# The query stage of a four-layer kernel, taken in groups of four tiles

**Profiler page.** One profiled execution on the slowest core, in us unless ns is written; L12 is line 12 of the kernel. 1 busy time (PEld: TensorE's weight loads), 2 busy tenths in 40 slices (PEclk: granted clock), 3 DMA queues, 4 the chain that ended last, 5 costly groups with the idle time before them and its releaser, 6 DMA issues. The chain is left out here.

```text
span 3062.8 us, 59858 instructions
## 1 busy us (share of the span) xinstructions
PE 2859.5 (93%) x20910; PEld 2463.4 (80%) x20910; DVE 2139.5 (70%) x3314; ACT 1696.9 (55%) x3063; POOL 1652.1 (54%) x1795
## 2 busy tenths in 40 slices
PE   5999999998889957999999999999999999977999
PEld 3999999997546635888888888888888888866998
DVE  4888888886412263877777787777777778766554
ACT  2666666663212214667666666666666666652443
POOL 3888888885221104565555655566565565631322
PEclk8999999999889978999999999999999999997999
DMA  4554454453711121111101111011110111122000
GB/s 135 152 151 144 147 151 143 147 151 83 212 52 46 41 54 48 59 51 37 59 29 59 49 38 59 29 59 48 39 58 30 59 35 52 36 78 94 7 6 12
DMA packets 107280, 225.11 MB, mean 74 GB/s; under 512 B 32224, under 2 KB 80464, under 8 KB 102192
## 3 DMA queue, kind: packets, MB, share of 16 engines
q1 hardware_dynamic: 101888, 215.86, 23.2%
q0 software_dynamic: 3216, 8.29, 0.8%
q10 hardware_dynamic: 2112, 0.12, 0.1%
HBM read 193.24 MB, written 27.33 MB: 72 GB/s over the span
## 5 line engine op out<-in xcount | busy, mean ns | idle before, releaser
L1561 DVE TENSOR_TENSOR a_probT<-a_p,a_probT 125x448 fp32r<-125x448 f32 x768 | 459.2, 617 | 155.4 <-ACT a_probT L1494 152.3
L1494 ACT CAST a_probT<-a_p 125x448 fp32r<-125x448 f32 x768 | 396.2, 538 | 255.2 <-PE a_p L1678 250.9
L1555 DVE TENSOR_REDUCE a_mxs<-a_s 112x1 f32<-112x1500 f32 x256 | 439.8, 1718 | 96.2 <-PE a_s L1666 92.7
L1693 PE MATMUL a_o<-a_probT,a_val 125*64 125x224 f32 x3072 | 473.1, 277 | 1.7 <-DVE a_probT L1561 0.9
L1678 PE MATMUL a_p<-ident,a_prob 112*125 112x112 f32 x3072 | 438.6, 274 | 2.5 <-DVE a_probT L1561 2.3
L1678 PEld LDWEIGHTS a_p<-ident,a_prob 112*125 112x125 f32 x3072 | 387.7, 188 | 43.7 <-issue 26.7
L1487 ACT ACTIVATE a_prob<-a_s,a_mxs 112x1500 f32<-112x1500 f32 x256 | 389.8, 1523 | 15.6 <-DVE a_mxs L1555 14.5
L1693 PEld LDWEIGHTS a_o<-a_probT,a_val 125*64 125x64 f32 x3072 | 337.7, 136 | 38.0 <-issue 24.5
L442 POOL TENSOR_TENSOR l_rows_lo<-l_raw,l_rows_hi 125x512 fp32r<-125x512 f32 x192 | 273.1, 1422 | 106.0 <-ACT l_rows_hi L477 106.0
L1411 POOL TENSOR_TENSOR a_two<-a_picked 64x224 f32<-64x224 f32 x128 | 84.5, 660 | 432.9 <-DVE a_picked L1573 432.9
L445 POOL TENSOR_TENSOR l_phik_lo<-l_phif,l_phik_hi 125x512 fp32r<-125x512 f32 x192 | 297.7, 1550 | 11.9 <-ACT l_phik_hi L483 11.9
(11 more groups left out here) (304 smaller groups left out, 7349.3 us busy)
## 6 DMA issues: line engine op xcount, KB each, us to landing
l_rawT<-in_ctxT SPq DMA_DIRECT2D x32, 1500.0 KB, 6.2
a_rawT<-in_ctxT SPq DMA_DIRECT2D x32, 1500.0 KB, 6.2
l_raw<-in_ctx SPq DMA_DIRECT2D x32, 1344.0 KB
e_wall<-in_L_ffn_w_gate_up SPq DMA_DIRECT2D x8, 1024.0 KB, 14.0
W_hi<-w_out_hi SPq DMA_DIRECT2D x32, 192.0 KB, 2.4
W_lo<-w_out_lo SPq DMA_DIRECT2D x32, 192.0 KB, 2.4
l_raw<-in_ctx SPq DMA_DIRECT2D x32, 156.0 KB
e_xb<-sorted_x SPq DMA_DIRECT2D x35, 129.0 KB, 2.1
```

The costliest lines, as they stand in the source:

```text
L1494: act.copy(p_target(j, f, 0), p_source(i)).then_inc(p_hi[i], 1)
L1555: dve.tensor_reduce(mxs[:, j:j + 1], s_bank[0:TT, :, 0:GW], AX.XY, ALU.max, negate=True).then_inc(max_done, 1)
L1561: dve.tensor_tensor(p_target(j, f, 1), p_source(i), p_target(j, f, 0).bitcast(F32), ALU.subtract).then_inc(p_read[i], 1)
L1693: mm = pe.matmul(o_bank[0:2 * PW, at:at + 2 * TT], flat(val[:, ch, j, :, :]), flat(probT[j % 2][:, ch, :, :]), start=(ch == 0), stop=(ch = ...
```

**Timings so far.**

| what | value |
|---|---|
| time, median of 3 runs | 3070.75 us (3070.58 to 3070.97) |
| profiled execution, its own time | 3064.5 us |
| profiled execution, span of the core | 3062.8 us |
| mean granted TensorE clock | 0.97 |
| TensorE busy | 2859.5 us (93%) |
| VectorE busy | 2139.5 us (70%) |
| ScalarE busy | 1696.9 us (55%) |
| GpSimd busy | 1652.1 us (54%) |

**Computes.**

```python
def _layernorm(x, axis=-1, eps=1e-05):
    m = jnp.mean(x, axis=axis, keepdims=True)
    v = jnp.var(x, axis=axis, keepdims=True)
    return (x - m) / jnp.sqrt(v + eps)

def _qdq(x):
    s = jnp.maximum(jnp.max(jnp.abs(x), axis=-1, keepdims=True) / 127.0, 1e-08)
    return jnp.clip(jnp.round(x / s), -127.0, 127.0) * s

q = _qdq(_layernorm(x)) @ _qdq(wq).T + bq        # the stage "queries"
...
attn = softmax(einsum("bnhd,bmhd->bhnm", q, k) * scale)
```

**Change tried.** Inside `queries`, statistics, the power, the normalisation, the reduction and the two small operations on the scales are done for one group of four tiles at a time (QG = 4, NG = 4). VectorE takes the statistics of group g + 2 between the normalisation and the quantisation of group g. The passes of the quantisation wait tile by tile. TensorE makes the two results of a group right behind that group's turned pairs, so the order of results goes by groups, not by halves of the width; ScalarE's copies and evictions follow that order. `in_order`, which was there before, makes an engine wait for each instruction that it is given. The diff, cut:

```diff
 ...
+        tiles = lambda g: range(g * QG, (g + 1) * QG)
+        of = lambda t, g: t[:, g * QG:(g + 1) * QG]
 
         @block.gpsimd
         def _(pool):
-            norm_pool(pool, n)
+            pool.memset(half[:, :], -0.5).then_inc(half_set, 1)
+            pool.wait_ge(half_set, 1)
+            for g in range(NG):
+                pool.wait_ge(var_done, g + 1)
+                pool.tensor_tensor(of(rstd, g), of(var, g), of(half, g), ALU.pow).then_inc(rstd_done, 1)
 
         @block.vector
         def _(dve):
-            norm_vector(dve, n, K["x"], xn)
-            dve.wait_ge(n["xn_done"], NT)
-            fake_quant(dve, small, 0, xn[:, :, :], xn, am[:, :], sc[:, :], iv[:, :], NT)
+            step = in_order(dve, small)
+
+            def statistics(g):
+                for t in tiles(g):
+                    dve.bn_stats(out=stats[:, t, :], in_=K["x"][:, t, :]).then_inc(stats_done, 1)
+                for t in tiles(g):
+                    dve.wait_ge(stats_done, t + 1)
+                    dve.bn_aggr(out=mv[:, t, :], in_=stats[:, t, :]).then_inc(mv_done, 1)
+                dve.wait_ge(mv_done, QG * (g + 1))
+                dve.tensor_scalar(of(var, g), of(mv[:, :, 1], g), 1e-5, None, ALU.add).then_inc(var_done, 1)
+
+            def normed(g):
+
+                dve.wait_ge(rstd_done, g + 1)
+                for t in tiles(g):
+                    dve.tensor_scalar(xn[:, t, :], K["x"][:, t, :], mv[:, t, 0:1], rstd[:, t:t + 1],
+                                      ALU.subtract, ALU.mult).then_inc(xn_done, 1)
+
+            def quantise(g):
+                dve.wait_ge(xn_done, QG * (g + 1))
+                step(dve.tensor_reduce(of(am, g), xn[:, g * QG:(g + 1) * QG, :], AX.X, ALU.max, apply_absolute_value=True))
+                step(dve.tensor_scalar(of(sc, g), of(am, g), 1.0 / 127.0, 1e-8, ALU.mult, ALU.max))
+                step(dve.reciprocal(of(iv, g), of(sc, g)))
+                for t in tiles(g):
+                    dve.tensor_scalar(xn[:, t, :], xn[:, t, :], iv[:, t:t + 1], MAGIC, ALU.mult, ALU.add).then_inc(quant, 1)
+                for t in tiles(g):
+                    dve.wait_ge(quant, 3 * QG * g + t - g * QG + 1)
+                    dve.tensor_scalar(xn[:, t, :], xn[:, t, :], MAGIC, 127.0, ALU.subtract, ALU.min).then_inc(quant, 1)
+                for t in tiles(g):
+                    dve.wait_ge(quant, 3 * QG * g + QG + t - g * QG + 1)
+                    dve.tensor_scalar(xn[:, t, :], xn[:, t, :], -127.0, sc[:, t:t + 1], ALU.max, ALU.mult).then_inc(quant, 1)
+
+            statistics(0)
+            statistics(1)
+            for g in range(NG):
+                normed(g)
+                if g + 2 < NG:
+                    statistics(g + 2)
+                quantise(g)
 
         @block.scalar
         def _(act):
             act.mul(bq_scaled[:, :], K["bq"][:, :], SCALE).then_inc(bq_done, 1)
             act.wait_ge(bq_done, 1)
-            for g in range(NT // 2):
-                act.wait_ge(t_full, g + 1)
-                act.copy(xnT[:, :, g * 2 * TT:(g + 1) * 2 * TT],
-                         t_bank[g % 4][:, 0:TG].rearrange("p (k n) -> p k n", k=KC)).then_inc(t_read, 1)
-            for q in range(KC * NG):
-                k, g = divmod(q, NG)
+
+            def turned(h):
+                act.wait_ge(t_full, h + 1)
+                act.copy(xnT[:, :, h * 2 * TT:(h + 1) * 2 * TT],
+                         t_bank[h % 4][:, 0:TG].rearrange("p (k n) -> p k n", k=KC)).then_inc(t_read, 1)
+
+            def result(g, k):
+                q = KC * g + k
                 act.wait_ge(q_full, q + 1)
                 act.activation(K["qT"][:, k, g * TG:(g + 1) * TG], q_bank[q % 4][:, 0:TG], ACT.Identity,
                                bias=bq_scaled[:, k:k + 1], scale=SCALE).then_inc(q_read, 1)
 
+            for g in range(NG):
+                turned(2 * g)
+                turned(2 * g + 1)
+                for k in range(KC):
+                    result(g, k)
+
         @block.tensor
         def _(pe):
-            for g in range(NT // 2):
-                pe.wait_ge(small, quantised(2 * g + 1))
-                if g >= 4:
-                    pe.wait_ge(t_read, g - 3)
-                transpose_tiles(pe, t_bank[g % 4], xn, g, K["ident"]).then_inc(t_full, 1)
-            pe.wait_ge(t_read, NT // 2)
-            for q in range(KC * NG):
-                k, g = divmod(q, NG)
-                if q >= 4:
-                    pe.wait_ge(q_read, q - 3)
-                for i in range(KC):
-                    mm = pe.matmul(q_bank[q % 4][:, 0:TG], K["T_wq"][:, i, k * P:(k + 1) * P], xnT[:, i, g * TG:(g + 1) * TG],
-                                   start=(i == 0), stop=(i == KC - 1))
-                mm.then_inc(q_full, 1)
+            for g in range(NG):
+                for h in (2 * g, 2 * g + 1):
+                    pe.wait_ge(quant, 3 * QG * g + 2 * QG + 2 * (h - 2 * g) + 2)
+                    if h >= 4:
+                        pe.wait_ge(t_read, h - 3)
+                    transpose_tiles(pe, t_bank[h % 4], xn, h, K["ident"]).then_inc(t_full, 1)
+                pe.wait_ge(t_read, 2 * g + 2)
+                for k in range(KC):
+                    q = KC * g + k
+                    if q >= 4:
+                        pe.wait_ge(q_read, q - 3)
+                    for i in range(KC):
+                        mm = pe.matmul(q_bank[q % 4][:, 0:TG], K["T_wq"][:, i, k * P:(k + 1) * P], xnT[:, i, g * TG:(g + 1) * TG],
+                                       start=(i == 0), stop=(i == KC - 1))
+                    mm.then_inc(q_full, 1)
 
 
 def softmax_attention(nc, a, K):
```

More of the change, by code:

```diff
@@ L1165, in queries @@
         am, sc, iv = (c.sb(f"q_{m}", [TT, NT]) for m in ("am", "sc", "iv"))
+        stats, mv = c.sb("q_stats", [TT, NT, 6]), c.sb("q_mv", [TT, NT, 2])
+        var, rstd, half = (c.sb(f"q_{m}", [TT, NT]) for m in ("var", "rstd", "half"))
         t_bank = [c.ps(f"q_t{i}", [P, 512]) for i in range(4)]
         q_bank = [c.ps(f"q_q{i}", [P, 512]) for i in range(4)]
-        n = norm_buffers(c, "n2")
-        small, t_full, t_read, q_full, q_read = (c.sem(f"q_{m}") for m in ("small", "t_full", "t_read", "q_full", "q_read"))
+        stats_done, mv_done, var_done, half_set, rstd_done = (
+            c.sem(f"q_{m}") for m in ("stats_done", "mv_done", "var_done", "half_set", "rstd_done"))
@@ L1170, in queries @@
+        xn_done, small, quant = (c.sem(f"q_{m}") for m in ("xn_done", "small", "quant"))
+        t_full, t_read, q_full, q_read = (c.sem(f"q_{m}") for m in ("t_full", "t_read", "q_full", "q_read"))
         bq_scaled, bq_done = c.sb("q_bq_scaled", [P, KC]), c.sem("q_bq_done")
         block = ctx.enter_context(nc.Block())
+        tiles = lambda g: range(g * QG, (g + 1) * QG)
+        of = lambda t, g: t[:, g * QG:(g + 1) * QG]
         @block.gpsimd
         def _(pool):
-            norm_pool(pool, n)
+            pool.memset(half[:, :], -0.5).then_inc(half_set, 1)
[3 more added lines that the diff above has]
+                pool.tensor_tensor(of(rstd, g), of(var, g), of(half, g), ALU.pow).then_inc(rstd_done, 1)
```

**Forecast.** VectorE's 33 us, then TensorE's 18 us with little overlap, were taken to bound the query stage. Ending at 1151.5 or 1148.5 gains 10 or 13 us; with 10.5 us gained the forecast was 3060.3 us, between 3056.5 and 3066.

**Outcome.** Run time stayed within half a per cent, down by 0.39%.

The changed kernel took 3060.16 us (median of 5 runs, 3053.89 to 3061.16) against 3070.78 us before (5 runs, 3070.58 to 3073.70): a ratio of 0.9961, with a 95% interval of 0.9949 to 0.9973. Timed again beside the kernel before it took 3057.76 us against 3072.48 us, a ratio of 0.9952 (0.9939 to 0.9966). It is faster, by 0.4 to 0.5%.

The account below looks back on a forecast made before the run.

Parts of the forecast that it names:

- The bound: Query stage: 33 us of VectorE are followed by 18 us of TensorE, little overlapping, in a stage of 51.2 us.
- VectorE's sum: VectorE in the query stage: most of the 3.13 us wait goes, small operations add about 2 us; end stays near 1143.
- The clock: TensorE in the query stage: clock rises within the first two groups, partly falls later; decides between 10 and 13 us gained.
- reckoning for half clock: End of the query stage with a result taking 3.0 us: the stage ends at 1151.5, a gain of 10 us.
- that for full clock: End of the query stage with a result taking 1.5 us: the stage ends at 1148.5, a gain of 13 us.
- a clock that never rises: Query stage: TensorE takes 8.4 us for each of four groups from about 1122, ending near 1156.6, gaining 5 us.
- The way to the end: Behind the query stage: attention starts behind its barrier with loads, so the gain, 10.5 us, should reach the end.
- the way named to a slower kernel: Attention: the shifted stage costs half a microsecond in each of 32 batches, 16 us, giving 3076 us; chance of slower 0.05.

**Why the prediction was right in the time and short in the stage.**

The prediction was 3060.3 us; the medians were 3060.16 and then 3057.76 us. The main cause of the gain is overlap: the query stage took 36.3 us in place of 51.3, because TensorE's work on three of four groups now lies under VectorE's, and only the last group is left behind it: 5.2 us of the stage lie behind VectorE's end, where 18.2 did.

- **The bound: right.** It said that VectorE's 33 us are followed by 18 us of TensorE with little overlap. The parts bear this out. With TensorE's new order alone (results right behind each group's turned pairs) the stage lost 4.7 us, with VectorE and GpSimd by groups alone 3.1 us, with both 15.0 us; 7.2 us of it need both. Before, the statistics, the power, the normalisation and the reduction of all tiles come ahead of the first quantised group, which reaches TensorE only 23.3 us into the stage. With statistics and power alone left whole it is there at 15.4 us, with everything by groups at 10.9. And results held until all pairs are turned leave TensorE mostly idle until VectorE is done (7.0 us of work in 22.4 with VectorE by groups and TensorE in the old order).
- **VectorE's sum: mis-sized.** It said that VectorE's end hardly moves, with 1 us of the wait for the power kept and 2 us of small operations added. The chain went from 33.1 to 31.0 us. The wait of 3.1 us went whole: GpSimd's power on four columns takes 1.0 to 1.2 us and VectorE's next statistics, 1.8 us, cover it. Doing the rest in four parts cost 2.4 us, near the 2 us said. Not foreseen was that the three passes of the quantisation, waiting tile by tile, overlap a little at their ends: from one group's first pass to the next was 3.28 us before, and the three passes now take 2.9 to 3.0, which saves 1.4 us in all. With statistics and power put back for all tiles at once the wait came back, VectorE's chain grew by 2.8 us and the stage by 3.1, to 39.3 us.
- **The clock: the step that failed.** It said that the clock would rise within the first two groups and fall again in part, and its gain of 10.5 us lies near its own reckoning for half clock (10 us), not near that for full clock (13). The clock rose within the first group's results (5.12 us, against 3.27 us for a later group) and did not fall: it was 1.00 from 1138 us to the end of the stage, and 5.2 us lay behind VectorE where the forecast time implies near 8. These 3 us are two thirds of what the stage gained beyond the forecast; the rest is VectorE's chain. The Trainium skill, in "TensorE: Matmul & The Clock Gate", section "Loop structure matters more than you think", says that the loop nest decides whether matmuls stay at full clock. The traces agree as far as they go: with results behind every group and gaps of about 1 us the granted clock held 1.00; with the turned pairs alone and gaps of 4 to 6 us it stayed 0.50. It stayed 0.50 in the kernel before as well, with the turned pairs alone and gaps of 1.53 us, so the runs do not show that the length of the gap is what decides.
- **How much of the gain is clock.** With matmuls that nobody reads added to the kernel before, its order unchanged and the clock at 1.00 in its tail, the stage took 47.8 us, 3.5 us less. From there the regrouping is worth 11.5 us, so without a change of clock it still gives most of the 15.0. It does not follow that the groups could do without the full clock. With statistics and power for all tiles at once the first group ran wholly at half clock, and the next began 8.5 us after it. Four groups at that pace, from where TensorE began in the changed kernel, would end near 1165 us; this estimate leaves 5.5 of the 15.0 us and is near the 5 us that the prediction named for a clock that never rises. No run had the new order at half clock throughout.
- **The way to the end: nearly right.** It said that the gain should reach the end. Behind the queries the two profiled executions of the changed kernel take 1902.3 and 1902.5 us, two of the kernel before 1901.0 each. What is given back arises in the last batch of the attention (2.2 to 2.3 us), where the granted clock was 0.55 and 0.59 over some 4 us, against 0.99 and 0.97 in the kernel before; up to that batch the changed kernel was about 1 us ahead. It goes with TensorE's new order: in all four traces that have it the attention, from the last eviction to the next stage's first instruction, took 1581.3 to 1581.7 us, in all four that have the old one 1580.1 to 1580.2. How an order in the query stage comes to act on the clock there stays open. Half a microsecond lost in each attention batch, the way named to a slower kernel, did not occur: up to the last one the batches lie as far apart as before.
- **Why the time fitted all the same: in part luck.** The stage gained 4.5 us more than the 10.5 forecast, and in the first comparison of medians 4.4 of its 15.0 us did not show. Take a second profiled execution of the kernel before, and the first of the changed kernel: the spans differ by 10.6 us, which is -15.0 in the queries, +2.9 ahead of the experts, +0.2 in the experts, +1.3 behind the queries. With a second profiled execution of the changed kernel they differ by 15.1 us: again -15.0 in the queries, +1.7 ahead of the experts, -3.3 in the experts, +1.5 behind. So the agreement of 3060.3 with 3060.16 owes something to scatter in stages that run before the change acts. The second comparison gave 14.7 us, and all ten timed executions of the changed kernel average 13.9 us below the fifteen of the kernel before that were timed beside them (3058.2 against 3072.1), near the 15.0 less what is given back behind.

**What to carry to other kernels.**

Where two engines work in turn, see how early the second may start: regrouping only the second engine's order was worth 4.7 us here and only the first one's 3.1, but both together 15.0. What remains is the first engine's chain plus one group of the second, so a wait left in that chain counts about in full as long as the second engine is done with the earlier groups when the last one comes (here it waited about 1 us for each of the last two). Before a gain is added up against a time, see from more than one trace how far the untouched stages differ: the expert stage alone took 364.6 and 371.2 us in two executions of one kernel.

**What the runs showed of the hardware.**

While GpSimd issues its 32 indirect writes in the expert stage, VectorE and ScalarE stood still in seven of the eight traces for up to 12.7 us at a time (10.6 in the changed kernel), and the profile shows no engine that ended these waits; it names the releaser "remote". The one trace without these waits, the first of the kernel before, has the same 32 writes and the shortest expert stage, 364.6 us against 367.9 to 371.4. What holds the engines was not tried.

GpSimd's power took 2.94 us for 112x16 values and 1.0 to 1.2 us for 112x4, so in four parts it costs 4.3 us of GpSimd instead of 2.94, all of it hidden here.
